# Gathers of four fields for 32 samples from one joined table, and tiles worked in four chunks

**Profiler page.** One profiled execution on the slowest core, in us unless ns is written; L12 is line 12 of the kernel. 1 busy time (PEld: TensorE's weight loads), 2 busy tenths in 40 slices (PEclk: granted clock), 3 DMA queues, 4 the chain that ended last, 5 costly groups with the idle time before them and its releaser, 6 DMA issues.

```text
span 174.4 us, 3226 instructions
## 1 busy us (share of the span) xinstructions
PE 161.8 (93%) x1324; PEld 150.0 (86%) x1324; DVE 74.1 (43%) x185; ACT 76.6 (44%) x192; POOL 106.5 (61%) x110
## 2 busy tenths in 40 slices
PE   6699989999789989999998999999899799998995
PEld 6566658998779879989998998999899689998993
DVE  6983652969912406662060295403305870000011
ACT  2067882435454660545546054545613364441021
POOL 4877787778977777777777777777777710000000
PEclk9999999999978999999999999999999999999999
DMA  5991001000001010100001100010011000000000
GB/s 125 347 288 17 11 13 17 13 13 17 4 8 15 15 32 11 15 15 15 11 19 20 24 15 15 11 19 12 15 32 15 11 9 6 0 0 21 0 0 0
DMA packets 6537, 5.44 MB, mean 31 GB/s; under 512 B 3097, under 2 KB 5849, under 8 KB 6394
## 3 DMA queue, kind: packets, MB, share of 16 engines
q1 hardware_dynamic: 3194, 3.52, 6.7%
q0 software_dynamic: 3328, 1.71, 6.5%
HBM read 4.93 MB, written 0.00 MB: 28 GB/s over the span
## 4 chain that ended last, share of the span: by engine, by line
POOL 55%; PE 19%; issue 17%; DVE 3%; DMA 3%; ACT 1%; POOLq 1%
POOL gathered L216 55%; PE bank L243 4%; PE bank L265 3%; PE bank L250 3%; PE bank L233 2%; DMA gathered<-in_tbl,ids_sb 2%; PE bank L295 2%; DVE xy L536 2%; DMA ids_sb<-in_ids 1%; PE bank L271 1%; DVE prodx L527 1%; POOLq L60 1%; PE bank L283 1%; PE bank L279 1%; PE bank L287 1%
## 5 line engine op out<-in xcount | busy, mean ns | idle before, releaser
L216 POOL DMA_INDIRECT gathered<-in_tbl,ids_sb x104 | 105.8, 1017 | 33.0 <-issue 31.4
L243 PE MATMUL bank<-xdiag,prodx 128*127 128x108 f32 x256 | 36.1, 285 | 0.3 <-ACT xdiag L366 0.3
L233 PE MATMUL bank<-ident 128*128 128x128 f32 x242 | 30.6, 289 | 2.1 <-POOL ident L210 1.5
L233 PEld LDWEIGHTS bank<-ident 128*128 128x128 f32 x242 | 29.6, 204 | 3.3 <-POOL ident L210 1.5
L243 PEld LDWEIGHTS bank<-xdiag,prodx 128*127 128x127 f32 x256 | 31.8, 195 | 0.5 <-ACT xdiag L366 0.5
L515 DVE STREAM_TRANSPOSE xp<-gathered 128x288 f32<-128x288 f32 (+2 forms) x16 | 6.5, 408 | 58.9 <-DMA gathered<-in_tbl,ids_sb 58.6
L366 ACT COPY xdiag<-xy 32x288 f32<-32x288 f32 (+2 forms) x64 | 25.0, 391 | 8.7 <-DVE xy L519 8.1
L376 ACT COPY tx<-bank 127x432 f32<-127x432 f32 x32 | 16.6, 518 | 24.4 <-PE bank L243 24.4
L250 PE MATMUL bank<-xdiag,xy 128*99 128x36 f32 x256 | 26.2, 250 | 0.0
L250 PEld LDWEIGHTS bank<-xdiag,xy 128*99 128x99 f32 x256 | 25.5, 169 | 0.0
L265 PE MATMUL bank<-tx,cx 127*128 127x128 f32 x208 | 23.9, 275 | 0.0
(11 more groups left out here) (61 smaller groups left out, 129.0 us busy)
## 6 DMA issues: line engine op xcount, KB each, us to landing
gathered<-in_tbl,ids_sb POOLq DMA_INDIRECT x104, 2.4
tx<-in_L_rec_W SPq DMA_DIRECT2D x1, 1088.0 KB, 7.6
wt<-in_W_top SPq DMA_DIRECT2D x2, 512.0 KB
tx<-in_L_rec_W SPq DMA_DIRECT2D x1, 576.0 KB, 4.0
w1raw<-in_L_rec_W SPq DMA_DIRECT2D x1, 338.0 KB, 3.2
zq<-ty SPq DMA_DIRECT2D x8, 36.0 KB
ids_sb<-in_ids SPq DMA_DIRECT2D x1, 52.0 KB, 2.1
dense_t<-in_dense_ctx SPq DMA_DIRECT2D x1, 32.0 KB, 7.3
```

Of the source, the lines that this page charges most:

```text
L216: pool.indirect_dma_start(gathered[:, t, f, :], None, tables[f], bass.IndirectOffsetOnAxis(ids_sb[:, t, f:f + 1], axis=0)).then_inc(gather ...
L233: nc.tensor.matmul(bank[b][:, 0:P], ident[:, :], ident[:, :], start=True, stop=True)
L243: mx = nc.tensor.matmul(bank[n % 3][0:XR, i * NX:(i + 1) * NX], px[:, s, :], d[:, s, :], start=True, stop=True)
```

**Starting point.**

| | before |
|---|---|
| time, median of 3 | 174.89 us (174.44 to 175.09) |
| profiled execution: its own time, its span | 176.22 us, 174.4 us |
| TensorE busy | 161.8 us (93%), granted clock 0.99 of full speed |
| GpSimd busy | 106.5 us (61%), of it 105.8 us in 104 gathers |
| VectorE busy | 74.1 us (43%) |
| ScalarE busy | 76.6 us (44%) |
| chain that ended last | GpSimd 55%, TensorE 19%, issue 17%, VectorE 3%, DMA 3% |

**Task.**

```python
# ids (512, 26); 26 tables of 1000 to 125000 rows x 32; W1 (128,26,26); W2 (128,128,26); all float32
e = stack([tbl_f[ids[:, f]] for f in range(26)], axis=1)          # (512, 26, 32)
x1 = einsum('bik,bjk,hij->bhk', e,  e, W1) + b1[None, :, None]
x2 = einsum('bik,bjk,hij->bhk', x1, e, W2) + b2[None, :, None]
z  = concatenate([x1, x2], axis=1).sum(-1)                        # (512, 256)
h  = concatenate([z, dense_ctx], axis=1)                          # (512, 272)
h  = maximum(h @ W_top1 + b_top1, 0)                              # 512 wide
h  = maximum(h @ W_top2 + b_top2, 0)                              # 256 wide
y  = h @ W_top3
```

**Patch.** The ids come in another order from the host: a gather now takes, on each of its 128 partitions, one row for one of four fields and one of 32 samples (two "mixed" gathers per tile take two fields of 64 samples), from one table made of all 26. The row numbers are the ids plus each table's first row, added on GpSimd. A tile still has 26 gathers. They come in the order of four chunks of 32 samples (eight slots of four), and the transposes, the products, the diagonal and the moments go chunk by chunk; the pairs inside group C are stored by distance. The warm-up products stand before the last chunk's moments (14 in place of 16 between tiles; the 54 ahead of tile 0 are gone), and the ten groups of late weight transposes stand before the last chunk of tile 0.

```diff
+    DIST, DISTC = NA // 2 + 1, NC // 2
     TA = tri(NA)
-    assert DIST * NA == TA
+    assert DIST * NA == TA and DISTC * NC + NC // 2 == tri(NC)
     RUNS = [(d, 0, d, NA - d) for d in range(DIST)] + [(d, NA - d, 0, d) for d in range(1, DIST)]
+    RUNS_C = ([(d, 0, d, NC - d) for d in range(DISTC)] + [(d, NC - d, 0, d) for d in range(1, DISTC)] +
+              [(DISTC, 0, DISTC, NC // 2)])
...
-    WARM, WARM_HD, WARM_FIRST, WARM_TILE = 14, 5, 54, 16
+    WARM, WARM_HD, WARM_TILE = 14, 5, 14
...
-            sp.dma_start(ids_sb[:, :, :], ids.rearrange("(t p) f -> p t f", p=P)).then_inc(ids_loaded, 16)
+            sp.dma_start(ids_sb[:, :, :], ids).then_inc(ids_loaded, 16)
+            sp.dma_start(bases_sb[:, :], bases).then_inc(ids_loaded, 16)
...
-            pool.wait_ge(ids_loaded, 16)
+            pool.wait_ge(ids_loaded, 32)
+            nc.gpsimd.tensor_tensor(rows_sb[:, :, :], ids_sb[:, :, :], at(bases_sb, 0, (0, TILES), (1, F)), ALU.add
+                                    ).then_inc(rows_ready, 1)
+            pool.wait_ge(rows_ready, 1)
+            def gather(t, slot, arrived):
+                pool.indirect_dma_start(gathered[:, t, slot, :], None, table,
+                                        bass.IndirectOffsetOnAxis(rows_sb[:, t, slot:slot + 1], axis=0)
+                                        ).then_inc(arrived, 16)
             for t in range(TILES):
-                for n, (f0, fields, _) in enumerate(PARTS):
-                    for f in range(f0, f0 + fields):
-                        pool.indirect_dma_start(gathered[:, t, f, :], None, tables[f],
-                                                bass.IndirectOffsetOnAxis(ids_sb[:, t, f:f + 1], axis=0)
-                                                ).then_inc(gathered_in[n][t], 16)
+                for b in range(2):
+                    gather(t, b * SLOTS, mixed_in[t][b])
+                    for h in (2 * b, 2 * b + 1):
+                        first = b * SLOTS + 1 + (h % 2) * 6
+                        for i in range(4):
+                            gather(t, first + i, ab_in[t][h])
+                        for i in range(4, 6):
+                            gather(t, first + i, c_in[t][h])
...
-            warm_up(WARM_FIRST)
             for t in range(TILES):
-                pe.wait_ge(diag_ready, NP * (t + 1))
-                pe.wait_ge(prod_ready, NP * (t + 1))
-                for n in range(4):
-                    moments(t, n * XU // 4, (n + 1) * XU // 4)
-                    if t == 0:
-                        if n == 1:
-                            pe.wait_ge(orders_added, 4)
-                        if n:
-                            weight_transposes(*LATE_PARTS[n - 1])
+                for h in range(CH):
+                    if t == 0 and h == CH - 1:
+                        pe.wait_ge(orders_added, 4)
+                        weight_transposes(EARLY, len(late))
+                    pe.wait_ge(diag_ready, 2 * (CH * t + h) + 2)
+                    pe.wait_ge(prod_ready, CH * t + h + 1)
+                    moments(t, h * XU // CH, (h + 1) * XU // CH)
+                    if h == CH - 2:
+                        warm_up(WARM_TILE, H2[1])
                 cin(t)
                 tower(t)
-                if t + 1 < TILES:
-                    warm_up(WARM_TILE, H2[1])
...
+            def diagonal(t, h, part):
                 d, x = xdiag[t % 2], xy[t % 2]
-                f0, fields, col = PARTS[n]
-                if t < 2 and n == 0:
+                f0, fields, col = ((0, NAB, NC), (NAB, NC, 0))[part]
+                if t < 2 and h == 0 and part == 0:
                     act.wait_ge(consts_ready, t + 1)
-                if t >= 2 and n == 0:
+                if t >= 2 and h == 0 and part == 0:
                     act.wait_ge(y_filled, XU * (t - 1))
-                act.wait_ge(x_transposed, NP * t + n + 1)
+                act.wait_ge(x_transposed, 2 * (CH * t + h) + part + 1)
                 for g in range(G):
-                    last = nc.scalar.copy(d[g * Q:(g + 1) * Q, :, g * J + f0:g * J + f0 + fields],
-                                          x[g * Q:(g + 1) * Q, :, col:col + fields])
+                    last = nc.scalar.copy(d[g * Q:(g + 1) * Q, h * QC:(h + 1) * QC, g * J + f0:g * J + f0 + fields],
+                                          x[g * Q:(g + 1) * Q, h * QC:(h + 1) * QC, col:col + fields])
                 last.then_inc(diag_ready, 1)
...
             empty_prep(0, NAB)
-            diagonal(0, 0)
+            diagonal(0, 0, 0)
+            diagonal(0, 0, 1)
             empty_prep(NAB, U1)
             empty_prep(U1, U1 + EARLY)
-            for n in range(1, NP):
-                diagonal(0, n)
+            diagonal(0, 1, 0)
+            diagonal(0, 1, 1)
             for t in range(TILES):
-                for n in range(4):
-                    sums(t, n * XU // 4, (n + 1) * XU // 4)
-                    if t == 0 and n:
-                        empty_prep(U1 + LATE_PARTS[n - 1][0], U1 + LATE_PARTS[n - 1][1])
+                sums(t, 0)
+                diagonal(t, 2, 0)
+                sums(t, 1)
+                diagonal(t, 2, 1)
+                sums(t, 2)
+                if t == 0:
+                    empty_prep(U1 + EARLY, U)
+                diagonal(t, 3, 0)
+                diagonal(t, 3, 1)
+                sums(t, 3)
                 if t + 1 < TILES:
-                    diagonal(t + 1, 0)
+                    diagonal(t + 1, 0, 0)
+                    diagonal(t + 1, 0, 1)
                 if t == 0:
                     act.wait_ge(tower_loaded, 16 * 7)
                 z_rows(t)
-                if t + 1 < TILES:
-                    diagonal(t + 1, 1)
                 hidden(t)
                 if t + 1 < TILES:
-                    for n in range(2, NP):
-                        diagonal(t + 1, n)
+                    diagonal(t + 1, 1, 0)
+                result(t)
+                if t + 1 < TILES:
+                    diagonal(t + 1, 1, 1)
...
+            def mixed(t, b):
+                x = xy[t % 2]
+                dve.wait_ge(mixed_in[t][b], 16)
+                if t >= 2 and b == 0:
                     dve.wait_ge(y_filled, XU * (t - 1))
-                    dve.wait_ge(diag_ready, NP * (t - 1))
-                if t or n:
-                    dve.wait_ge(prod_ready, NP * t + n)
-                src = (t * F + f0) * E
-                nc.vector.transpose(at(xp, col if n == 3 else 0, (1, fields), (w, Q)),
-                                    at(gathered, src, (E, fields), (1, E)))
-                if n < 2:
-                    nc.vector.transpose(at(xp, NA, (1, DIST - 1), (w, Q)), at(gathered, src, (E, DIST - 1), (1, E)))
-                nc.vector.transpose(at(x, col, (1, fields), (XYW, Q)),
-                                    at(gathered, src, (E, fields), (1, E))).then_inc(x_transposed, 1)
-            def products(t, n):
+                    dve.wait_ge(diag_ready, 2 * CH * (t - 1))
+                if t or b:
+                    dve.wait_ge(prod_ready, CH * t + 2 * b)
+                src = gathered[:, t, b * SLOTS:b * SLOTS + 1, :]
+                nc.vector.transpose(at(x, 2 * b * QC * XYW + NC + NA - 1, (QC * XYW, 2), (NA, 2), (XYW, QC)), src)
+                nc.vector.transpose(at(xp, NA - 1, (XPA, 2), (WRAP, 2), (XPW, QC)), src)
...
+            def chunk_ab(t, h):
                 x, px = xy[t % 2], prodx[t % 2]
+                s0, a, first = h * QC, (h % 2) * XPA, (t * F + h // 2 * SLOTS + 1 + (h % 2) * 6) * E
+                dve.wait_ge(ab_in[t][h], 16 * 4)
+                nc.vector.transpose(at(xp, a, (WRAP, 2), (1, NA - 1), (XPW, QC)), at(gathered, first, (E, 4), (1, E)))
+                nc.vector.transpose(at(xp, a + NA, (WRAP, 2), (1, 4), (XPW, QC)),
+                                    at(gathered, first, (2 * E, 2), (1, E)))
+                nc.vector.transpose(at(x, s0 * XYW + NC, (NA, 2), (1, NA - 1), (XYW, QC)),
+                                    at(gathered, first, (E, 4), (1, E))).then_inc(x_transposed, 1)
+                dve.wait_ge(x_transposed, 2 * (CH * t + h) + 1)
+                for i in range(2):
+                    nc.vector.tensor_tensor(at(px, s0 * XR + i * TA, (XR, QC), (NA, DIST), (1, NA)),
+                                            at(x, s0 * XYW + NC + i * NA, (XYW, QC), (0, DIST), (1, NA)),
+                                            at(xp, a + i * WRAP, (XPW, QC), (1, DIST), (1, NA)), ALU.mult)
+                nc.vector.tensor_tensor(at(x, s0 * XYW + NC + NAB, (XYW, QC), (NA, NA), (1, NA)),
+                                        at(x, s0 * XYW + NC + NA, (XYW, QC), (0, NA), (1, NA)),
+                                        at(xp, a, (XPW, QC), (1, NA), (0, NA)), ALU.mult)
+            def chunk_c(t, h):
+                x, px = xy[t % 2], prodx[t % 2]
+                s0, first = h * QC, (t * F + h // 2 * SLOTS + 5 + (h % 2) * 6) * E
+                dve.wait_ge(c_in[t][h], 16 * 2)
```

(163 more changed lines are left out.)

7 lines of the change are left out of this document (removed).

**Outcome.** The kernel now needs 11.3% more time.

The changed kernel takes 194.78 us (median of 4, 193.66 to 196.32) against 174.99 us before: ratio 1.113, 95% interval 1.103 to 1.123. It is slower, by 19.8 us.

A forecast was written before the change was run, and what follows sets the result against it. The prediction took GpSimd's gathers to bound the kernel: 174.9 - 9.8 (moments moved ahead of the last gathers) + 1.0 (later first gather) + 0.3 (short instructions) + 0.4 (TensorE waits) gives 166.8 us, range 164.0 to 170.5.

The forecast's parts named there:

- A tile's 26 gathers take 32.4 us, and the first comes 1.0 us later: GpSimd: 0.94 us and 0.30 us of issue per gather; first gather waits for a second load and an addition.
- The two gathers stretched beside VectorE's additions: GpSimd: two gathers stretched to 3.65 and 3.99 us beside 34 additions, costing about 5.8 us, left in the sum.
- Only a quarter of the moments, 3.2 us, stays behind the last gathers: Last tile: of 13.0 us of moments and sums, only the last chunk's 3.2 us follow the gathers; 9.8 us less.
- TensorE needs 30.7 us a tile: TensorE: 13.0 moments, 14.4 layers and tower, 3.3 warm-ups, against 32.4 us of gathers; 0.4 us added for tower waits.
- In tile 0 the slack should hide a lower clock: Tile 0: TensorE loses the long warm-up and may run at lower clock for a while, which slack there should hide.
- The strongest way to the other side: Short VectorE and ScalarE instructions make TensorE wait some 3 us per tile, ending near 177 us; slower given 0.05.
- the forecast's main sum: Whole kernel, gather-bound: 174.9 - 9.8 + 1.0 + 0.3 gives 166.4 us; 0.4 us for TensorE's waits makes 166.8.

**Why the prediction was wrong.**

The forecast was 166.8 us, faster, with a range of 164.0 to 170.5; measured were 194.8 us.

**The main cause** is that TensorE, which has almost no slack in this kernel, runs dry ahead of a tile's third chunk and then works at half clock. The change put part of ScalarE's copies of that chunk's diagonal behind the sums of the chunk before, so TensorE idles 1.4 us in each of tiles 1 to 3, and in tiles 1 and 2 the granted clock is 0.50 for the next 10 us. With only the order of those copies changed, from tile 1 on, the kernel took 180.2 us, and a tile 31.7 us in place of 38.1. With 8 more products that nothing reads put into the idle stretch, waits unchanged, the clock stayed at 1.00 in tiles 1 to 3 and it took 184.6 us. **The second cause** is tile 0's order: warm-ups at half clock ahead of the weight transposes, and the last diagonal behind their copies. With these two changed together and nothing else, it took 184.3 us. With both causes removed it took 169.7 us, which is 25.1 of the 28 us by which the forecast missed. Of the 2.9 us left, the one gap that remains, 2.8 us ahead of tile 0's third chunk with half clock behind it, is a likely part; no run removed it from that kernel.

Point by point:

- *A tile's 26 gathers take 32.4 us, and the first comes 1.0 us later.* The first part was right: with the joined table a gather takes 0.94 us as before. The first gather began 0.6 us later, and the last at 138.24, 1.1 us earlier than before.
- *The two gathers stretched beside VectorE's additions stay in the sum at 5.8 us.* Nearly right: 3.59 and 3.50 us beside the additions, 5.2 us of stretch.
- *Only a quarter of the moments, 3.2 us, stays behind the last gathers: 9.8 us less.* It did not come about, since the gathers no longer set the end. When the last of them had begun, TensorE was still on tile 2, and it began the last tile's fourth chunk at 173.5.
- *TensorE needs 30.7 us a tile, plus 0.4 for waits in the tower, against 32.4 of gathers.* This is the step that failed. I added up TensorE's work at full clock and took it that the work would be there when TensorE was. The sum leaves out the places in ScalarE's program where a chunk's diagonal can't start before TensorE has finished the chunk before. They stand in the diff. Each is an idle stretch by construction, and the clock multiplied it: a stretch that costs 1.6 us from product to product became 6.4, and the tile took 38.1 us. Without it the tile takes 31.7 us, so the sum itself was 0.6 us short.
- *In tile 0 the slack should hide a lower clock.* Wrong. I took tile 0 for idle, because the kernel before had room for 54 warm-ups there. But once the gathers no longer set the pace, whatever tile 0 loses comes out at the end: with the two changes to its order, tile 1 started 10.9 us earlier, 9.7 of it by that edit, and the kernel took 10.5 us less.
- *The strongest way to the other side: short instructions queued before the tower's activations make TensorE wait 3 us in every tile, ending near 177 us.* The side was right and TensorE does set the pace, but the mechanism was another. The wait for VectorE in the tower is 0.64 us a tile, and the tile without the gap, with all the short instructions in place, is faster than the 32.1 us of before. The price of the clock was missing there too.

That the kernel with both orders changed, at 169.7 us, falls within the stated range does not bear the forecast's main sum out: its last gather begins at 139.31, when TensorE is already on the last tile, and its tiles start 31.7 us apart. TensorE sets that time, not the gathers.

For the 19.2 us of span between the two profiled executions: tile 1 starts 2.3 us later (82.85 for 80.51), tiles 1 and 2 take 6.0 us more each, and the last tile takes 4.8 us more, of which the warm-ups inside it are 3.2 and its idle stretch 1.6. 2.3 + 12.0 + 4.8 gives 19.1. Of the 2.3 us, some 1.2 to 1.7 belong to this execution: its clock was 0.50 from 10 to 12 us, in the weight preparation, and in five of the six kernels tested afterwards, all the same up to there, it was not.

What stays open is when the clock falls. The same gap of 1.4 us was followed by a fall in tiles 1 and 2 of the changed kernel and not in tile 3; with only tile 0's order changed it was followed by one in tiles 1 and 3 and not in tile 2. The code of these tiles is the same in both kernels, so the cost of such a gap is not fixed by the program alone. The Trainium skill, in "TensorE: Matmul & The Clock Gate" (Part 1: The HAM clock gate), says that the point at which the clock rises varies between runs of one kernel. The rows agree: with tile 0 the same in three kernels, the 14 warm-ups behind its first gap took 6.12, 5.91 and 5.11 us.

**What to carry to other kernels.**

When work is cut into chunks that several engines pass on, write each engine's program beside the others' and look for a producer's step for the next chunk that stands behind its consumer step for this one: that is an idle stretch in every round, whatever the busy shares say. On TensorE, price such a stretch by what comes behind it at half clock, not by its own length, knowing that the fall need not come every time. A second stretch of the same kind may be hidden under filler work: with the 14 warm-ups moved into the first gap, the kernel stayed at 194.7 us, as a gap of 2.7 us ahead of the fourth chunk came to light. So reorder the producer rather than move the filler. And before counting on overlap with a slow stream, check that the other engine has slack at its real pace: here 31.7 to 32.1 us of 32.4.

**What the runs showed that I had not expected.**

An idle stretch of 1.4 us was followed by some 10 us at half clock in four of the six tiles that had it, in the profiles of two kernels, and giving TensorE 8 more useless products ahead of each third chunk made the kernel 10.2 us faster. The clock also came back late: in the run where TensorE waited for the whole tile it stayed at half through 25 us of moments in which TensorE was busy 24.5 us, and was at 1.00 again only from 113, in the layer products that follow them. In tiles 0 to 3 of the changed kernel it rose within the warm-ups or the layer products (in tile 0 it was still 0.53 from 60 to 70), never within the moments. What made it rise there is not shown; the products that kept TensorE from idling are shown to have prevented the fall.
